# Gate and up projections as Strassen's block product, with the activations parked in DRAM before the down projection

**Trace summary.** One profiled execution on the slowest core, in us unless ns is written; L12 is line 12 of the kernel. 1 busy time (PEld: TensorE's weight loads), 2 busy tenths in 40 slices (PEclk: granted clock), 3 DMA queues, 4 the chain that ended last, 5 costly groups with the idle time before them and its releaser, 6 DMA issues.

```text
span 1193.7 us, 16031 instructions
## 1 busy us (share of the span) xinstructions
PE 1111.8 (93%) x5382; PEld 917.0 (77%) x5382; DVE 581.6 (49%) x1339; ACT 314.0 (26%) x601; POOL 360.0 (30%) x305
## 2 busy tenths in 40 slices
PE   5788988889689899999999999999999999999996
PEld 4666777678468688888888888888888888888885
DVE  6889888897853515432542253225215214314314
ACT  5445555556221112111211121112112111112110
POOL 6554645454779851000000005992000000000000
PEclk9889999899899899999999999999999999999998
DMA  5111121101244230200020004340200200200200
GB/s 204 45 36 62 38 70 53 62 36 61 88 150 124 80 97 1 88 2 18 0 88 0 18 17 143 106 124 27 71 19 18 70 18 2 86 18 1 71 1 35
DMA packets 35901, 66.95 MB, mean 56 GB/s; under 512 B 4112, under 2 KB 4112, under 8 KB 35728
## 3 DMA queue, kind: packets, MB, share of 16 engines
q1 hardware_dynamic: 35856, 66.37, 17.0%
HBM read 49.58 MB, written 16.78 MB: 56 GB/s over the span
## 4 chain that ended last, share of the span: by engine, by line
PE 76%; DVE 12%; issue 7%; POOL 2%; ACT 1%; DMA 0%; DVEq 0%; ACTq 0%; SPq 0%; POOLq 0%
PE bank L458 24%; PE bank L460 24%; PE bank L459 24%; DVE acc L990 4%; PE bank L585 1%; PE bank L469 1%; PE bank L525 1%; DVE dt_p L966 1%; DVE state L1009 1%; PE bank L529 1%; DVE ysum L1019 1%; DVE y_lo_b L1027 1%; PE bank L517 1%; DVE xin L924 1%; PE bank L534 0%
## 5 line engine op out<-in xcount | busy, mean ns | idle before, releaser
L458 PE MATMUL bank<-hf_hi,slot_hi 128*128 128x512 f32 x800 | 313.1, 391 | 5.7 <-DVE prod L1144 5.7
L460 PE MATMUL bank<-hf_hi,slot_lo 128*128 128x512 f32 x800 | 312.1, 390 | 0.0
L459 PE MATMUL bank<-hf_lo,slot_hi 128*128 128x512 f32 x800 | 312.0, 390 | 0.0
L1144 DVE TENSOR_TENSOR prod<-bank,prod 128x512 f32<-128x512 f32 x100 | 69.0, 690 | 458.1 <-PE bank L460 458.1
L458 PEld LDWEIGHTS bank<-hf_hi,slot_hi 128*128 128x128 f32 x800 | 150.7, 188 | 37.3 <-DVE prod L1144 6.1
L460 PEld LDWEIGHTS bank<-hf_hi,slot_lo 128*128 128x128 f32 x800 | 150.6, 188 | 31.5
L459 PEld LDWEIGHTS bank<-hf_lo,slot_hi 128*128 128x128 f32 x800 | 150.8, 188 | 31.1
L1237 POOL TENSOR_TENSOR slot_hi<-stage,one 128x512 fp32r<-128x512 f32 x75 | 84.3, 1124 | 292.0 <-DMA stage<-in_w_ffn 292.0
L813 ACT ACTIVATE prod<-bank 128x512 f32<-128x512 f32 x100 | 59.8, 598 | 373.2 <-PE bank L460 371.6
L458 PE MATMUL bank<-slot_hi,act_hi 128*128 128x512 f32 x400 | 156.3, 391 | 0.0
L460 PE MATMUL bank<-slot_hi,act_lo 128*128 128x512 f32 x400 | 155.8, 390 | 0.0
(11 more groups left out here) (150 smaller groups left out, 1288.1 us busy)
## 6 DMA issues: line engine op xcount, KB each, us to landing
stage<-in_w_ffn SPq DMA_DIRECT2D x75, 256.0 KB, 2.6
xin<-in_x SPq DMA_DIRECT2D x18, 256.0 KB, 3.0
xres<-in_x SPq DMA_DIRECT2D x16, 256.0 KB, 2.6
h_scratch<-h1b SPq DMA_DIRECT2D x16, 256.0 KB, 2.9
xh_scratch<-xres SPq DMA_DIRECT2D x16, 256.0 KB, 2.0
res<-xh_scratch SPq DMA_DIRECT2D x16, 256.0 KB, 4.8
x_scratch<-res SPq DMA_DIRECT2D x16, 256.0 KB, 2.1
xf<-x_scratch SPq DMA_DIRECT2D x16, 256.0 KB, 2.9
```

The costliest lines, as they stand in the source:

```text
L458: nc.tensor.matmul(psum, ah, bh, start=start and i == 0, stop=False)
L459: nc.tensor.matmul(psum, ah, bl, start=False, stop=False)
L460: mm = nc.tensor.matmul(psum, al, bh, start=False, stop=stop and i == n - 1)
L1144: V.tensor_tensor(prod[:], bank[B_UP][:], prod[:], ALU.mult).then_inc(prod_ready, 1)
```

**Old kernel.**

| | us |
|---|---|
| time, median of 3 runs (lowest, highest) | 1197.89 (1197.87, 1198.91) |
| span of the profiled execution | 1193.7 |
| TensorE matmul busy | 1111.8 (93%) |
| VectorE busy | 581.6 (49%) |
| ScalarE busy | 314.0 (26%) |
| GpSimd busy | 360.0 (30%) |
| TensorE in the chain that ended last | 76% |
| moved by DMA | 66.95 MB |

**Computes.**

```python
res = hidden_states
h = rmsnorm(hidden_states, ln1_w)
h = res + mamba2(h, w_in, conv_w, conv_b, A_log, D, dt_bias, w_out)
res = h
h2 = rmsnorm(h, ln2_w)
mlp = silu(h2 @ gate_w.T) * (h2 @ up_w.T) @ down_w.T     # 1792 inner features
return res + mlp
...
up = jnp.einsum('td,fd->tf', xf, W_up)                   # 1376 inner features
gate = jax.nn.silu(jnp.einsum('td,fd->tf', xf, W_gate))
h = gate * up
y = jnp.einsum('tf,df->td', h, W_down)
...
x = _layernorm(x + _L0_attn_ref(x, ...))
x = _layernorm(x + _L0_ffn_ref(x, ...))
```

**Modification.** The MLP and the feed-forward network now go through two super-tiles of 1024 tokens each (four phases in all, two of 14 inner tiles and two of 11). In a phase the kernel first makes gate and up of all inner tiles, then down. One inner tile is a product of 2 by 2 blocks: the rows are gate and up, the contraction is two halves of 256, the columns are two halves of 512 tokens. Seven block products of 6 matmuls each (42) give it, on sums of weight blocks that GpSimd forms and on sums of input blocks that VectorE and GpSimd form, and VectorE puts the results together with four additions. The product of gate and up is stored in DRAM and read back, split by ScalarE and VectorE, for two sweeps of down (512 tokens each, 12 matmuls per inner tile as before). The gate and up weights stream through a ring of four slots and are read, summed and split again in every phase; the down weights then lie in the same ring. GpSimd and ScalarE share the splitting of weights. The loops over tiles of these stages are unrolled. In the mixer, ScalarE takes the sum of squares for the second RMS norm chunk by chunk, two inner tiles of weights are prepared in the last tiles, and the work on a padded tile past the last one falls away.

```diff
-T2 = 512
-CPF = T2 // P
-NT2 = L // T2
+HALF = 512
+SUPER = 2 * HALF
+NS = L // SUPER
+CPF = HALF // P
 F_MLP, F_FFN = 14, 11
+FS = [F_MLP] * NS + [F_FFN] * NS
...
+BLOCKS = 7
+BW = 2 * P
+SLOTS = 4
...
+    act_dram = nc.dram_tensor("act_scratch", [UNITS, P, SUPER], F32, kind="Internal").ap()
...
-    slots_at = place[0]
-    w_hi, w_lo = [], []
-    for f in range(F_MLP):
-        w_hi.append(sb(f"slot{f}_hi", [PIECES * DM], F32R))
-        w_lo.append(sb(f"slot{f}_lo", [PIECES * DM], F32R))
...
+    slot_hi = [sb(f"slot{s}_hi", [BLOCKS, 2, P], F32R, ring_at + SLOT_BYTES * s) for s in range(SLOTS)]
+    slot_lo = [sb(f"slot{s}_lo", [BLOCKS, 2, P], F32R, ring_at + SLOT_BYTES * s + SLOT_BYTES // 2)
+               for s in range(SLOTS)]
+    n_pos = SLOTS * SLOT_BYTES // DN_BYTES
+    dn_hi = [sb(f"dn{p}_hi", [DM], F32R, ring_at + DN_BYTES * p) for p in range(n_pos)]
+    dn_lo = [sb(f"dn{p}_lo", [DM], F32R, ring_at + DN_BYTES * p + DN_BYTES // 2) for p in range(n_pos)]
...
+        UNIT_BANKS = [[0, 1, 2, 3], [5, 6, 7, 4]]
...
+            def load_weights(g):
+                if g < 2:
+                    sp.dma_start(early[g][:, 0:4, :], w_gu[weight_row(g)]).then_inc(early_in[g], 16)
+                elif g < UNITS:
+                    reached(sp, wt_lo, 4 * (g - W_BUFS + 1))
+                    sp.dma_start(w32[g % W_BUFS][:, 0:4, :], w_gu[weight_row(g)]).then_inc(w32_in[g % W_BUFS], 16)
+            def load_down(d):
+                reached(sp, down_lo, d - 1)
+                sp.dma_start(d32[d % 2][:], w_dn[weight_row(d)]).then_inc(d32_in[d % 2], 16)
...
+            def store_act(g):
+                sp.wait_ge(prod0_ready, g + 1)
+                sp.wait_ge(prod1_ready, g + 1)
+                sp.dma_start(act_dram[g], prod[g % 2][:].rearrange("p h t -> p (h t)")).then_inc(act_out[g % 2], 16)
+            def load_act(ph, s, f):
+                n, g = step0(ph) + s * FS[ph] + f, U0[ph] + f
+                if s == 0:
+                    sp.wait_ge(act_out[g % 2], 16 * (g // 2 + 1))
+                reached(sp, alo_ready, n - STEP_BUFS + 1)
+                sp.dma_start(araw[n % STEP_BUFS][:], act_dram[g][:, s * HALF:(s + 1) * HALF]).then_inc(
+                    araw_in[n % STEP_BUFS], 16)
...
+                        if s == 0 and f == 0:
+                            for d in range(F):
+                                if units_before(ph, d) == 4 and d + 2 < F:
+                                    load_down(U0[ph] + d + 2)
+                            if ph < NPH - 1:
+                                for v in range(3):
+                                    load_weights(U0[ph] + F + v)
+                        if n + STEP_BUFS < 2 * F:
+                            load_act(ph, (n + STEP_BUFS) // F, (n + STEP_BUFS) % F)
...
-            def ffn_tile(tile, span, normed, first=False, last=False):
...
+            def product(psum, slot, wb, xb, start):
+                for k in range(2):
+                    for i, (w, h) in enumerate(((slot_hi, hf_hi), (slot_hi, hf_lo), (slot_lo, hf_hi))):
+                        mm = nc.tensor.matmul(psum[:], w[slot][:, wb, k, :], h[:, xb, k, :],
+                                              start=start and k == 0 and i == 0, stop=k == 1 and i == 2,
+                                              skip_group_check=True)
+                return mm
+            def unit(ph, u):
+                g, slot = U0[ph] + u, slot_of(ph, u)
+                b1, b2, b3, b4 = (bank[b] for b in UNIT_BANKS[set_of(ph, u)])
+                pe.wait_ge(wt_lo, 4 * (g + 1))
+                if u == 0:
+                    pe.wait_ge(hf0_lo, PAIRS * (ph + 1))
+                    pe.wait_ge(hfx_lo, PAIRS * (ph + 1))
+                if u == 0 and ph == 0:
+                    pe.wait_ge(exp_done, 2 * NCH)
+                if u == 1 and ph == 0:
+                    pe.wait_ge(y_summed, NCH)
+                    pe.wait_ge(s_updated, NCH)
+                    pe.wait_ge(xb_copied, NCH)
+                if u == 1 and ph:
+                    pe.wait_ge(res_ready, CPF * 2 * ph)
+                if u >= 2:
+                    pe.wait_ge(silu0_done, g - 1)
+                product(b1, slot, 0, 0, True).then_inc(p1_full, 1)
+                if u >= 2:
+                    pe.wait_ge(u2_ready, g - 1)
+                product(b2, slot, 4, 4, True).then_inc(p6_full, 1)
+                if u >= 2:
+                    pe.wait_ge(prod0_ready, g - 1)
+                product(b3, slot, 5, 5, True).then_inc(p7_full, 1)
+                if u == 1 and ph == 0:
+                    pe.wait_ge(h1_ready, NCH)
+                if u >= 2:
+                    pe.wait_ge(prod1_ready, g - 1)
+                product(b4, slot, 3, 3, True).then_inc(p5_full, 1)
+                pe.wait_ge(p1_copied, g + 1)
+                product(b1, slot, 1, 1, False).then_inc(gate0_full, 1)
+                if u == 0 and ph == 0:
+                    pe.wait_ge(h1_ready, NCH - 1)
+                    out_project(Tile(NT1 - 1), CPT - 1)
+                pe.wait_ge(u3_ready, g + 1)
+                product(b3, slot, 2, 6, False).then_inc(up0_full, 1)
+                pe.wait_ge(up1_ready, g + 1)
+                product(b4, slot, 6, 2, False).then_inc(gate1_full, 1)
+            def down_step(ph, s, f):
+                F, n = FS[ph], step0(ph) + s * FS[ph] + f
+                a, p = n % STEP_BUFS, pos_of(ph, f)
+                pe.wait_ge(alo_ready, n + 1)
+                pe.wait_ge(down_lo, U0[ph] + f + 1)
+                for c in range(CPF):
+                    if f == 0 and s == 0:
+                        pe.wait_ge((silu0_done, u2_ready, prod0_ready, prod1_ready)[c], U0[ph] + F - 1)
+                    elif f == 0:
+                        pe.wait_ge(res_ready, CPF * 2 * ph + c + 1)
+                    psum = bank[UNIT_BANKS[1 - LAST_SET[ph]][c]]
+                    tok = slice(c * P, (c + 1) * P)
+                    nc.tensor.matmul(psum[:], a_hi[a][:, tok], dn_hi[p][:], start=f == 0, stop=False)
+                    nc.tensor.matmul(psum[:], a_hi[a][:, tok], dn_lo[p][:], start=False, stop=False)
+                    mm = nc.tensor.matmul(psum[:], a_lo[a][:, tok], dn_hi[p][:], start=False, stop=f == F - 1)
+                    if f == F - 1:
+                        mm.then_inc(acc_full, 1)
+                    elif c == CPF - 1:
+                        mm.then_inc(step_done, 1)
...
+            for ph in range(NPH):
+                for f in range(FS[ph]):
+                    unit(ph, f)
+                for s in range(2):
+                    for f in range(FS[ph]):
+                        if s == 0 and ph < NPH - 1 and f in pair_steps(ph):
+                            transpose_pair(ph + 1, pair_steps(ph).index(f))
+                        down_step(ph, s, f)
...
+            def high_of_weights(g):
+                slot, src = slot_at(g), early[g] if g < 2 else w32[g % W_BUFS]
+                if g in (2, 3):
+                    act.wait_ge(wt_lo, 4 * (g - 1))
+                act.wait_ge(sums_ready, 4 * (g + 1))
+                nc.scalar.activation(slot_hi[slot][:], src[:, 1:8, :].rearrange("p b (k m) -> p b k m", k=2),
+                                     ACT.Copy).then_inc(wt_hi, 1)
...
+                reached(act, up0_ready, g - 1)
+                reached(act, gate1_ready, g - 1)
+                nc.scalar.activation(u2[g % 2][:], b1[:], ACT.Copy).then_inc(p1_copied, 1)
+                if ph == 0 and u < 2:
+                    y_or_square(u)
+                if u + 3 < F:
+                    if u == 0 and ph:
+                        steps_before(act, step0(ph) - 1)
+                    if u >= 1:
+                        act.wait_ge(gate1_full, g)
+                    high_of_weights(g + 3)
+                else:
+                    act.wait_ge(gate1_full, g)
+                    for f in range(F):
+                        if units_before(ph, f) == u - (F - 4):
+                            high_of_down(ph, f)
+                act.wait_ge(gate0_full, g + 1)
+                reached(act, prod0_ready, g - 1)
+                nc.scalar.activation(sg[g % 2][:], b1[:], ACT.Silu).then_inc(silu0_done, 1)
+                if u == F - 1:
+                    for n in range(2):
+                        high_of_act(ph, n)
+                act.wait_ge(gate1_ready, g + 1)
+                nc.scalar.activation(b4[:], b4[:], ACT.Silu).then_inc(silu1_done, 1)
...
+            def sums_of_pair(ph, j):
+                q = PAIRS * ph + j
+                b = bank[0 if ph == 0 else UNIT_BANKS[LAST_SET[ph - 1]][2 * (j % 2)]]
+                dve.wait_ge(x32_copied, q + 1)
+                dve.wait_ge(t_full, 2 * q + 1)
+                V.tensor_tensor(x32[:, 2, :], x32[:, 0, :], b[:, 0:BW], ALU.subtract).then_inc(t_sum, 1)
+                dve.wait_ge(t_sum, 3 * q + 1)
+                V.tensor_tensor(x32[:, 3, :], x32[:, 1, :], x32[:, 2, :], ALU.subtract).then_inc(t_sum, 1)
+                dve.wait_ge(t_sum, 3 * q + 2)
```

(128 more changed lines are left out.)

983 lines of the change are left out of this document (565 added, 418 removed).

**Estimate beforehand.** The prediction took TensorE alone to bound the kernel from the mixer's end on, and summed 1198 - 68 + 13 + 10 + 5 - 3 = 1155 us, with a range of 1136 to 1180 us.

**After the run.** New time over old: 1.0155, so slower.

The changed kernel took 1215.86 us (median; lowest 1212.35, highest 1221.64) against 1198.05 us before: a ratio of 1.0155, 95% interval 1.0131 to 1.0178. It is 18 us slower where 43 us faster was forecast. The profiled execution has a span of 1214.8 us (1193.7 before).

The account below looks back on a forecast made before the run.

Parts of the forecast that it names:

- 68 us saved on TensorE: Gate and up: 2400 matmuls become 2100, and 300 times 0.227 us takes 68 us off the path.
- 13 us of new waits: Change from gate and up to down: 4 to 5 us of idle TensorE in each of three phases.
- 10 us at the end of the mixer: VectorE, already busy 9.2 of 10 us, gets norm, sums and splits of 1024 tokens instead of 512: about 10 us.
- 5 us of small waits: Sweep ends and single waits were to cost some 5 us.
- 3 us given back: Mixer: dropping the padded tile was to give back 3 us.
- the added vector work hides: Gate and up: added work hides behind 42 matmuls, 9.5 us an inner tile; VectorE's seven passes take 4.8 us.
- 7.4 us of 9.5 per inner tile: Gate and up: GpSimd's low part, about 4.7 us, and four sums, 2.7 us, just hide behind the matmuls.
- The feared slow side: Gate and up: GpSimd beside VectorE, or the block product chain, takes 11 us per inner tile; about 1230 us; slower 0.06.
- the fourth parked activation: Change to down: its read, requested behind 1.75 MB of weights at about 400 GB/s, waits some 4.4 us.

**Why the prediction was wrong.**

The forecast was 1155 us, in a range of 1136 to 1180, from 68 us saved on TensorE, 13 us of new waits where gate and up give way to down, 10 us at the end of the mixer, 5 us of small waits and 3 us given back. The kernel took 1215.9 us instead of 1198.1. The main cause: from the first gate and up matmul to the last down matmul, 66.6 of the 68 us saved were given back, as 40.7 us more of waits of TensorE (46.4 us, all in the down sweeps, against 5.7), some 18 us of matmuls at the lower clock behind such waits, and 8 us of small delays. The second cause is that this work starts 22.5 us later.

**The saving was right.** The prediction took 300 matmuls off TensorE at 0.227 us each, and held that the added vector work hides behind the 42 that are left per inner tile. Its seven passes of VectorE per inner tile are what the kernel has: five additions (the description of the change says four) and two products. Between 400 and 500 us of the changed kernel TensorE is busy for 100.0 of 100 us at full clock. GpSimd, which the prediction put at 7.4 us of 9.5 per inner tile, took 4 times 1.19 and 4 times 0.76 us, 7.8 us, and hid as well. The feared slow side, 11 us per inner tile, did not come.

**The step that failed is the price of the down sweeps.** The sum had 13 us for waits at the change from gate and up to down, 5 us for sweep ends and all single waits, and nothing for the clock. The first part held: its mechanism, the read of the fourth parked activation asked for behind 1.75 MB of weights (2.0 MB in two phases, 1.5 in the third), cost 5.9, 4.9 and 0.4 us, 11.2 us in all. The 5 us did not: all other waits of TensorE there sum to 35.2 us, and the lower clock behind the waits (0.43 us from start to start of two matmuls instead of 0.227) cost some 18 us more. Three mechanisms were missed:

- ScalarE stands 6 us for a down weight that is not needed yet and whose staging buffer came free late, with silu and the first activation behind it: gaps of 5.3, 5.2, 4.6 and 2.6 us at the start of the four down stages. With a third staging buffer for down weights alone the kernel took 1201.3 us, 14.5 less.
- In the second sweep, a request for the next phase's weights waits for a buffer, and the activations' reads wait behind it in the issuing engine's order: gaps of 2.8, 2.8 and 5.6 us.
- GpSimd forms twelve weight sums in one block of 9.8 us, ahead of a sum that ScalarE needs. With the reads of all activations but the first three left out, this block became the next hold, up to 7.2 us a phase, and the kernel took 1194.3 us, 21.6 less.

With only the order of requests and sums changed, and all reads kept, the kernel took 1191.3 us, 24.5 less; with that and the third buffer it took 1176.9 us, 39.0 less. So the round trip of the activations through DRAM was not what cost most of the time: in that last kernel, which makes it in full, TensorE's waits for activations are 8.0 us in all. What cost it were operations that are not urgent, standing ahead of urgent ones in the order of an engine or of the request queue, at three or four places per phase. What the later requests and the spread-out sums each bring was not measured apart. With these two edits the change is 1.65% faster than the kernel before (interval 1.38% to 1.93%), and its stretch from the first gate and up matmul to the last down matmul is 45.5 us shorter than before, close to the 50 us (68 less 13 and 5) of the forecast. What then still parts it from 1155 us is mostly the late start.

**The second term that failed is the end of the mixer: 10 us less 3 us were forecast, and gate and up started 22.5 us later.** The prediction took VectorE, already busy for 9.2 of 10 us there, for the limit. Its busy time in the last mixer tile, in which time blocked beside GpSimd is counted, did grow, from 20.3 to 44.0 us, but so did its idle time, from 5.8 to 14.7 us. It was the busiest engine there, and still not at work throughout. The last mixer tile began 10.1 us sooner, more than the 3 us for the dropped padded tile, and then took 58.7 us instead of 26.1. The direction was right and the size was not. What sets the size is only partly known. With the sums of input blocks and their splits cut to a few columns in this phase the tile took 52.6 us; with the norm's root moved one tile ahead 56.2 us; with that and another order of transposes, projection and weight splits 54.6 us. (Four other executions with the same mixer as the changed kernel had 59.5 us.) None of the three brought the kernel below 1209 us. At the very end of that tile in the changed kernel, the last low part that TensorE waits for has its input at 358.98 us and is begun at 362.25: it stands in VectorE's order behind a low part for the mixer, which waits for a high part that ScalarE makes after a weight split of 1.68 us. A chain remains that goes through four pairs of chunks one after another, each from transpose to copy, sum, high part and low part, between the steps of the last two mixer chunks. That it is this chain that sets the size is argued from the trace, not shown; the cause of most of the 32.6 us stays open.

**What to carry to other kernels.**

When a change moves work from one engine to several that run in a fixed order, cost the engine totals first, but then walk through each change of stage and ask, for every engine and the request queue, what stands ahead of the operation that is needed next. Each misplaced item costs its own wait once per phase, and TensorE pays again in lower clock when it resumes. Before judging that a buffer in DRAM is too slow, ask for its data ahead of prefetches and see what is left.

**What was not expected of the hardware.**

VectorE operations of 8 columns lasted as long as a GpSimd operation beside them. In the changed kernel, with GpSimd at work without a pause (start us, length us):

```profile
307.33 4.39 POOL L1605 TENSOR_TENSOR slot_lo<-early,slot_hi 128x448 fp32r<-128x448 f32 x4 [4.29 <-ACT slot_hi L958]
...
309.61 1.05 DVE L1150 SCALAR_TENSOR_TENSOR h_tmp<-h_var,h_rstd 128x8 f32<-128x8 f32 x1
310.69 1.05 DVE L1153 TENSOR_TENSOR h_tmp<-h_tmp,h_rstd 128x8 f32<-128x8 f32 x1
```

With the same operations moved to a place where GpSimd had just paused:

```profile
298.51 0.17 DVE L1153 TENSOR_TENSOR h_tmp<-h_tmp,h_rstd 128x8 f32<-128x8 f32 x1
...
298.92 0.17 DVE L1150 SCALAR_TENSOR_TENSOR h_tmp<-h_var,h_rstd 128x8 f32<-128x8 f32 x1
```

1.05 us against 0.17 us for the same instruction; the four GpSimd operations beside it took 4.39 us, 1.1 us each. So eleven small steps that follow each other took 12 us. Moving them out shortened the last mixer tile from 59.5 to 56.2 us, so they are a small part of its length.

It also shows in the low parts of the activations: their median is 0.69 us, 27 of 100 took over 0.9 us, and the longest took 3.03 us, beside a GpSimd operation of 2.96 us. One of these held TensorE, in the third phase:

```profile
969.12 2.88 POOL L1624 TENSOR_TENSOR hf_lo<-x,hf_hi 128x1280 fp32r<-128x1280 f32 x1 [1.45 <-ACT hf_hi L999]
969.59 2.96 DVE L1372 TENSOR_TENSOR a_lo<-araw,a_hi 128x512 fp32r<-128x512 f32 x1 [4.02 <-ACT a_hi L1010]
972.60 0.80 PE L789 MATMUL bank<-dn_hi,a_hi 128*128 128x512 f32 x1 [2.95 <-DVE a_lo L1372]
```

The 2.95 us that TensorE waits here are not a late read but this low part, some 2.3 us longer than the median one.

VectorE's additions of gate and up, which read one operand from PSUM, kept their 0.69 us (0.70 at most) while GpSimd was busy for 45 of 50 us. The Trainium skill ("SBUF — State Buffer", section "Who interferes with whom") states that a VectorE instruction with two SBUF inputs contends with a GpSimd instruction that reads SBUF, over a port pair that is an exclusive lock. The trace agrees: the operations shown, which have two SBUF inputs, end only after the GpSimd operation that was at work when they began, and those with one operand in PSUM keep their time.
